# Key parts written in 128 rows, ones spread late, second context loaded early; first exponents after four heads' maxima

**Profiler page.** One profiled execution on the slowest core, in us unless ns is written; L12 is line 12 of the kernel. 1 busy time (PEld: TensorE's weight loads), 2 busy tenths in 40 slices (PEclk: granted clock), 3 DMA queues, 4 the chain that ended last, 5 costly groups with the idle time before them and its releaser, 6 DMA issues. The chain is left out here.

```text
span 709.2 us, 14451 instructions; the slowest of 8 cores (703.6 to 709.2 us)
## 1 busy us (share of the span) xinstructions
PE 611.4 (86%) x5125; PEld 372.5 (53%) x5125; DVE 463.1 (65%) x1366; ACT 393.0 (55%) x1005; POOL 139.1 (20%) x197
## 2 busy tenths in 40 slices
PE   5079499999998699999973799999999986996996
PEld 4035255455554366666640255555555544663876
DVE  5268378878785278888876967777777715554122
ACT  3126366767677467777750066665666662772441
POOL 3101100101002067676750001010000004400000
PEclk9669799999999899999985589999999996996998
DMA  4674838169364700000002022713810005200000
GB/s 108 138 172 107 147 86 139 46 138 196 89 144 106 126 1 2 1 1 2 1 2 69 5 64 48 148 24 88 135 24 1 2 2 168 70 1 1 1 1 12
DMA packets 23671, 46.37 MB, mean 65 GB/s; under 512 B 8766, under 2 KB 15046, under 8 KB 22736
## 3 DMA queue, kind: packets, MB, share of 16 engines
q1 hardware_dynamic: 22048, 44.67, 29.7%
q10 hardware_dynamic: 1552, 0.79, 0.5%
HBM read 34.74 MB, written 10.31 MB: 64 GB/s over the span
## 5 line engine op out<-in xcount | busy, mean ns | idle before, releaser
L905 ACT ACTIVATE x_probs<-x_exp_ps 128x400 f32<-128x400 f32 (+1 forms) x384 | 184.1, 506 | 106.2 <-PE x_exp_ps L766 99.6
L740 PE MATMUL x_max_ps<-x_k_st,x_q_st 96*100 96x512 bf16 (+1 forms) x384 | 155.1, 415 | 45.4 <-DMA x_k_st<-x_k_dram 28.2
L971 DVE TENSOR_REDUCE x_max_parts<-x_max_ps 100x1 f32<-100x512 f32 (+1 forms) x192 | 116.2, 652 | 44.6 <-PE x_max_ps L740 42.1
L968 DVE CUSTOM_DVE_ANT_0 x_piece_masked<-x_max_ps,x_mask_q 100x512 bf16<-100x512 f32 (+1 forms) x192 | 118.8, 656 | 38.7 <-PE x_max_ps L740 35.8
L766 PE MATMUL x_exp_ps<-x_q_st,x_k_st 102*128 102x200 bf16 (+1 forms) x768 | 131.1, 254 | 7.4 <-ACT x_probs L905 5.4
L766 PEld LDWEIGHTS x_exp_ps<-x_q_st,x_k_st 102*128 102x128 bf16 (+1 forms) x768 | 70.7, 101 | 65.2 <-ACT x_probs L905 21.0
L740 PEld LDWEIGHTS x_max_ps<-x_k_st,x_q_st 96*100 96x100 bf16 x384 | 49.5, 130 | 96.2 <-issue 31.1
L780 PE MATMUL x_o_ps<-x_probs,x_v 128*18 128x200 f32 x1536 | 84.7, 338 | 1.6 <-ACT x_probs L905 1.6
L762 PE MATMUL x_exp_ps<-x_mask_k,ident_bf 128*128 128x400 bf16 x192 | 65.7, 342 | 3.8 <-ACT x_probs L905 3.7
L653 POOL TENSOR_TENSOR x_k_parts<-x_k_rest,x_k_parts 128x512 bf16<-128x512 f32 (+1 forms) x24 | 26.3, 1100 | 174.1 <-ACT x_k_parts L890 174.1
L1463 ACT ACTIVATE cell_probs<-cell_s_ps,cell_neg_top 100x100 f32<-100x100 f32 x192 | 50.7, 355 | 0.2 <-DVE cell_neg_top L1514 0.2
(11 more groups left out here) (253 smaller groups left out, 945.8 us busy)
## 6 DMA issues: line engine op xcount, KB each, us to landing
x_k_dram<-x_k_parts SPq DMA_DIRECT2D x24, 361.0 KB
x_k_st<-x_k_dram SPq DMA_DIRECT2D x7, 1083.0 KB, 11.1
x_ctx_raw<-in_ctx SPq DMA_DIRECT2D x8, 704.0 KB
x_k_st<-x_k_dram SPq DMA_DIRECT2D x7, 722.0 KB, 15.2
x_k_st<-x_k_dram SPq DMA_DIRECT2D x8, 361.0 KB, 17.1
x_q_st<-x_q_dram SPq DMA_DIRECT2D x42, 50.0 KB, 2.0
moe_w<-in_L_ffn_w SPq DMA_DIRECT2D x1, 2048.0 KB, 10.9
x_k_st<-x_k_dram SPq DMA_DIRECT2D x7, 180.5 KB, 6.1
```

The costliest lines, as they stand in the source:

```text
L740: nc.tensor.matmul(max_ps[i % 3][0:S, 0:w], q_st[r][0:SPLIT, h // 2, (h % 2) * S:(h % 2) * S + S], k_st[r][0:SPLIT, h // 2, c0:c0 + w], st ...
L905: nc.scalar.activation(probs[i % (2 * GROUP)][0:k, :], exp_ps[i % 2][0:k, 0:4 * S], ACT.Exp, scale=SCALE).then_inc(xs.exp_out, 1)
L968: nc.vector.tensor_tensor_reduce(piece_masked[:, i % 2, 0:w], piece, mask_q[:, c0:c0 + w], 1.0, LEAST, ALU.add, ALU.max, max_parts[:, h, j ...
L971: nc.vector.tensor_reduce(max_parts[:, h, j:j + 1], piece, AX_X, ALU.max).then_inc(xs.max_out, 1)
```

**Old kernel.**

| what | us |
|---|---|
| time, median of 3 runs (713.9 to 715.06) | 714.97 |
| the profiled execution: its time / the span of its slowest core | 711.09 / 709.2 |
| TensorE busy in the span | 611.4 (86%) |
| VectorE busy | 463.1 (65%) |
| ScalarE busy | 393.0 (55%) |

**Computes.**

```python
# x (32,100,128); context (32,1444,128); two layers, each: cross-attention, then a small network
def cross_attention(x1, x2, wq, wk, wv, wo):              # 16 heads of 8
    q, k, v = heads(x1 @ wq.T), heads(x2 @ wk.T), heads(x2 @ wv.T)
    dots = einsum('bhnd,bhmd->bhnm', q, k) * 8 ** -0.5    # layer 1: -1e9 where the mask forbids
    return merge(softmax(dots, axis=-1) @ v) @ wo.T

x = x + tanh(g_xattn[0]) * (cross_attention(layernorm(x), ctx, ...) + bo)
x = x + tanh(g_ffn[0]) * cell_ffn(layernorm(x))           # six self-attention nodes
x = x + tanh(g_xattn[1]) * cross_attention(layernorm(x), ctx, mask, ...)
x = x + tanh(g_ffn[1]) * moe_ffn(layernorm(x))            # self-attention, eight experts
```

**Change tried.**

- The key parts lie in device memory as 3 x 128 rows of 1444 (before: 3 x 16 x 8 rows, in the order of the stacked rows), and are read back in six transfers of 16 rows x 8 pairs instead of three. The query parts lie as 128 rows of 3 x 200 and are written in one transfer instead of three.
- The ones in `x_k_st` are spread in three separate transfers, the first behind the first half of the first context's keys, the others behind its second half; before, all three came ahead of the key writes.
- The second context is loaded once the first is transposed, ahead of the key writes; before, behind the reads of the first half. Its nine preparation steps stand in slots 0, 1, 2, 4, ... 14 of the ramp instead of 3, 5, ... 19.
- In each layer's ramp the maxima start in its tenth slot, one a slot, so that 15 are issued ahead of the first exponent product instead of 30; from there two a slot come until the old distance of 30 is reached. The first sequence's first half is split and placed in two portions of four heads, and its exponents go through all keys of heads 0 to 3 and then of heads 4 to 7.

```diff
-        self.k_dram = [nc.dram_tensor(f"x_k_dram{r}", [3, PAIR, PAIRS, SK], BF16).ap() for r in range(3)]
-        self.q_dram = [nc.dram_tensor(f"x_q_dram{r}", [3, PAIR, PAIRS, 2 * S], BF16).ap() for r in range(3)]
+        self.k_dram = [nc.dram_tensor(f"x_k_dram{r}", [3, D, SK], BF16).ap() for r in range(3)]
+        self.q_dram = [nc.dram_tensor(f"x_q_dram{r}", [D, 3, 2 * S], BF16).ap() for r in range(3)]
...
-            sp.dma_start(self.k_dram[n % 3][part].rearrange("r p n -> p r n"), k_parts[:, part, :]).then_inc(self.k_written[n % 3][part], 16)
+            sp.dma_start(self.k_dram[n % 3][part], k_parts[:, part, :]).then_inc(self.k_written[n % 3][part], 16)
...
-    def read_k(self, sp, n, pairs, landed):
-        for first, length in RUNS:
-            sp.dma_start(self.k_st[n % 3][PAIR * first:PAIR * (first + length), pairs, :],
-                         self.k_dram[n % 3][0:length, :, pairs, :].rearrange("a r p n -> (a r) (p n)")).then_inc(landed, 16)
-    def read_k_part(self, sp, n, part, pairs, landed):
-        for j, (_, k_part) in enumerate(PRODUCTS):
-            if k_part == part:
+    def read_k(self, sp, n, pairs, landed, parts=WHOLE_K):
+        for j, (_, part) in enumerate(PRODUCTS):
+            if part in parts:
                 sp.dma_start(self.k_st[n % 3][PAIR * j:PAIR * (j + 1), pairs, :],
-                             self.k_dram[n % 3][part, :, pairs, :].rearrange("r p n -> r (p n)")).then_inc(landed, 16)
+                             self.k_dram[n % 3][part].rearrange("(p r) n -> r p n", r=PAIR)[:, pairs, :]).then_inc(landed, 16)
...
-        for part in range(3):
-            sp.dma_start(self.q_dram[n % 3][part].rearrange("r p n -> p r n"),
-                         self.q_par[:, part, :, :].rearrange("d t q -> d (t q)")).then_inc(self.q_written[n % 3], 16)
+        sp.dma_start(self.q_dram[n % 3], self.q_par[:, :, :, :].rearrange("d a t q -> d a (t q)")).then_inc(self.q_written[n % 3], 16)
...
-                         self.q_dram[r][part].rearrange("r p n -> r (p n)")).then_inc(self.q_in[r], 16)
+                         self.q_dram[r][:, part, :].rearrange("(p r) n -> r p n", r=PAIR)).then_inc(self.q_in[r], 16)
...
+    def spread_ones(self, sp, r):
         sp.wait_ge(self.ones_set, self.ONES)
-        for r, k_st in enumerate(self.k_st):
-            first = 1 if r == 0 else 0
-            sp.dma_start(k_st[SPLIT:FOLD, first:PAIRS, :],
-                         self.k_st[0][SPLIT:FOLD, 0:1, :].to_broadcast([FOLD - SPLIT, PAIRS - first, SK])
-                         ).then_inc(self.ones_in, 16)
+        first = 1 if r == 0 else 0
+        sp.dma_start(self.k_st[r][SPLIT:FOLD, first:PAIRS, :],
+                     self.k_st[0][SPLIT:FOLD, 0:1, :].to_broadcast([FOLD - SPLIT, PAIRS - first, SK])
+                     ).then_inc(self.ones_in[r], 16)
...
+    AHEAD = 15
...
-        RAMP_SPACED = tuple(HALF + 3 + 2 * m for m in range(PREP))
+        RAMP_SPACED = tuple(HALF + k for k in (0, 1, 2, 4, 6, 8, 10, 12, 14))
...
+        order += [("xn", lo + 1), ("q", lo + 1), ("place", lo, 0), ("place", lo, 2)]
...
         def maxima_at(b, s):
+            def issued(t):
+                return max(0, min(AHEAD + t + 1 + max(0, t + 1), t + 1 + LEAD + MAXES // 2))
             t = (b - lo) * SLOTS + s
-            if t < -LEAD:
-                of_half = MAXES // 2
-                pieces = [k for k in range(of_half) if k * (HALF - LEAD) // of_half == t + HALF]
-            else:
-                pieces = [t + LEAD + MAXES // 2]
-            return [(lo + k // MAXES, k % MAXES) for k in pieces if k < B * MAXES]
+            return [(lo + k // MAXES, k % MAXES) for k in range(issued(t - 1), issued(t)) if k < B * MAXES]
+        placed = {-1: (lo, 0), 8: (lo, 2), PLACE: (lo, PAIRS // 2)}
+        split = {-4: (lo, 0), 5: (lo, 2), SPLIT_SLOT: (lo, PAIRS // 2)}
+        for n in range(lo + 1, hi):
+            start = (n - lo) * SLOTS
+            placed.update({start + PLACE - HALF: (n, 0), start + PLACE: (n, PAIRS // 2)})
+            split.update({start + SPLIT_SLOT - HALF: (n, 0), start + SPLIT_SLOT: (n, PAIRS // 2)})
         def placed_at(b, s):
-            n, f = (b, 1) if s < HALF else (b + 1, 0)
-            return (n, f) if s % HALF == PLACE and n < hi else None
+            return placed.get((b - lo) * SLOTS + s)
         def split_at(b, s):
-            n, f = (b, 1) if s < HALF else (b + 1, 0)
-            return (n, f) if s % HALF == SPLIT_SLOT and n < hi else None
+            return split.get((b - lo) * SLOTS + s)
+        def pairs_from(n, p0):
+            return 2 if n == lo and p0 < PAIRS // 2 else PAIRS // 2
+        def split_number(n, p0):
+            before = 2 * n + lo // B
+            return before + p0 // 2 if n == lo else before + 1 + p0 // (PAIRS // 2)
...
-        def of_slot(i):
+        def of_slot(n, i):
             f, s = i // HALF, i % HALF
+            if n == lo and f == 0:
+                return f, s % CH, 2 * (s // CH)
             return f, s // 2, 4 * f + 2 * (s % 2)
+        def needs_place(n, i):
+            if n == lo and i < HALF:
+                return 2 * (i // CH) if i % CH == 0 else None
+            return PAIRS // 2 * (i // HALF) if i % HALF == 0 else None
...
-                    xs.read_k_part(sp, 0, 0, halves[0], xs.half_in)
+                    xs.read_k(sp, 0, halves[0], xs.half_in, (0,))
                     xs.write_k(sp, 0, k_parts, (2,))
                     for part in (1, 2):
                         xs.await_k_written(sp, 0, (part,))
-                        xs.read_k_part(sp, 0, part, halves[0], xs.half_in)
-                    xs.load_ctx(sp, A, 1)
+                        xs.read_k(sp, 0, halves[0], xs.half_in, (part,))
+                    xs.spread_ones(sp, 0)
...
-                    xs.spread_ones(sp)
+                    sp.wait_ge(xs.prep_out, 3)
+                    xs.load_ctx(sp, A, 1)
                     stack_first_k()
                     sp.dma_start(xs.mask_raw[:, :], A["mask_SxS2_bk0"]).then_inc(xs.mask_in, 16)
+                    xs.spread_ones(sp, 1)
+                    xs.spread_ones(sp, 2)
...
+                    if needs_place(n, i) is not None:
+                        pe.wait_ge(misc_out, at_misc[("place", n, needs_place(n, i))] + 1)
+                    if i == 0 and n < 3:
+                        pe.wait_ge(xs.ones_in[r], 16)
...
-                    for i in range(GROUP * w, GROUP * (w + 1), 2):
-                        f, ch, pair0 = of_slot(i)
-                        for tile in range(4):
-                            pair, t = pair0 + tile, tile % 2
+                    for i in range(GROUP * w, GROUP * (w + 1)):
+                        f, ch, pair0 = of_slot(n, i)
+                        for t in range(2):
+                            pair, tile = pair0 + t, (pair0 + t) % 4
                             mm = nc.tensor.matmul(o_ps[32 * tile:32 * tile + 2 * (XD + 1), f * 2 * S:(f + 1) * 2 * S],
                                                   v[n % 3][:, ch, 2 * pair:2 * pair + 2, :].rearrange("k h d -> k (h d)"),
-                                                  probs[(i + tile // 2) % (2 * GROUP)][:, t * 2 * S:(t + 1) * 2 * S],
+                                                  probs[i % (2 * GROUP)][:, t * 2 * S:(t + 1) * 2 * S],
                                                   start=(ch == 0 and f == 0), stop=(ch == CH - 1), skip_group_check=True)
...
                     else:
                         nc.vector.tensor_reduce(max_parts[:, h, j:j + 1], piece, AX_X, ALU.max).then_inc(xs.max_out, 1)
-                def split_max(n, f):
+                def split_max(n, p0):
                     chain = chains["top"]
-                    chain.begin(2 * n + f)
-                    h0, p0 = XH // 2 * f, PAIRS // 2 * f
-                    heads, pairs = slice(h0, h0 + XH // 2), slice(p0, p0 + PAIRS // 2)
-                    dve.wait_ge(xs.max_out, n * MAXES + (f + 1) * MAXES // 2)
+                    chain.begin(split_number(n, p0))
+                    end = p0 + pairs_from(n, p0)
+                    heads, pairs = slice(2 * p0, 2 * end), slice(p0, end)
+                    dve.wait_ge(xs.max_out, n * MAXES + 2 * end * len(COLS))
                     chain.link(nc.vector.tensor_reduce(top[:, heads], max_parts[:, heads, :], AX_X, ALU.max))
                     def by_pairs(ap):
```

More of the change, by code:

```diff
@@ L216 @@
 PRODUCTS = ((0, 0), (0, 1), (0, 2), (1, 0), (1, 1), (2, 0))
-RUNS = ((0, 3), (3, 2), (5, 1))
 WHOLE_K = (0, 1, 2)
@@ L271, in __init__ @@
         self.ones_set = sem("ones_set")
-        self.ones_in = sem("ones_in")
+        self.ones_in = [sem(f"ones_in{r}") for r in range(3)]
         self.k_in = [sem(f"k_in{r}") for r in range(3)]
@@ L373, in write_q @@
         sp.wait_ge(self.q_out, n + 1)
-        for part in range(3):
-            sp.dma_start(self.q_dram[n % 3][part].rearrange("r p n -> p r n"),
```

(47 more changed lines are left out.)

**After the run.** Slower: a run takes 1.1% more time than it did.

| | before | after |
|---|---|---|
| time, median of 4 (us) | 714.43 (713.69 to 715.06) | 722.34 (718.97 to 725.04) |
| ratio after / before | | 1.0114, 95% interval 1.0088 to 1.0140 |
| profiled execution: time / span of the slowest core | 711.09 / 709.2 | 718.97 / 717.0 |
| median span of the eight cores, same executions | 707.5 | 713.7 |

What follows compares the result with a forecast made beforehand. The prediction took both ramps to be bound by waits, not a busy engine; gains of about 16 us in layer 0 and 2 in layer 1, nothing elsewhere, gave 715 - 18 = 697 us, between 690 and 706.

Steps and rivals of the forecast that it cites:

- 16 in layer 0: Layer 0's ramp: gain about 16 us, the doubled slots ending near 70 where the stall before ended at 86.16.
- 2 in layer 1: Layer 1's ramp: gain about 2 us, first exponent near 400, five early, with half given back by the doubled slots.
- bound by waits, not by a busy engine: Both layers' ramps, where the change acts: waits set the time, such as TensorE's 19.13 and 9.08 us idle in layer 0.
- The early first exponents: Start of the exponentials: first exponent product in layer 0 at about 45 instead of 60, in layer 1 near 400.
- Fifteen slots at some 1.5 us: Layer 0 after the first exponent: eighteen postponed maxima return two a slot, fifteen slots at 1.5 us, three at 0.9.
- not half: Layer 1 after the first exponent: the doubled slots give back half of the early start, leaving about 2 us.
- The keys of the second context, some 17 us sooner ready ... then no longer stop anything: Layer 0: the second context's keys come some 17 us sooner, so TensorE's 9.08 us stall before 86.16 disappears.
- My way to a slower kernel: Short-row reads and query pieces double landing times, keys are waited for, doubled slots outweigh the early start: about 719; slower 0.03.
- Nothing behind either ramp to change: The rest of the kernel after each layer's ramp: no change in time, so only the ramps' 18 us count.

**Why the prediction was wrong.**

I forecast 697 us, 18 us faster: 16 in layer 0, 2 in layer 1. The kernel took 722.34, 7.9 us slower than the kernel before. On the median core layer 0 ended 2.3 us later than before, and layer 1, from its first maximum to its last exponential, took 203.2 us instead of 200.6.

**The main cause of the slower kernel, which the prediction did not see.** The change orders the exponents of the first half of each layer's first sequence by groups of four heads. The products with the values then use two column groups of TensorE (blocks of 32 output partitions) instead of four, and a group of sixteen matmuls takes 1.53 us instead of 0.88. Six such groups a layer are 3.9 us (6 x 0.65), in slots in which TensorE was busy 98% of the time already. The prediction put this term at nothing and started from ramps "bound by waits, not by a busy engine"; the slots behind layer 1's ramp are not. Two column groups alone, put into the kernel before, made it 0.84% slower (717.25 us beside 711.56; of these 6 us 2.8 lie in layer 1, and the rest is not fully traced); the change with four groups was only 0.32% slower than before, instead of 1.14%. Layer 1 shows it most cleanly: every kernel measured with two groups took 203.0 to 203.6 us there, every one with four 199.4 to 200.6. The Trainium skill, "TensorE: Matmul & The Clock Gate", part 3 (packing small matmuls), says that matmuls whose outputs start at different 32-partition steps run at the same time in the array; the 1.53 and 0.88 us agree.

**The early first exponents: right in size.** I expected the first exponent product of layer 0 near 45 instead of 60 and of layer 1 near 400 instead of 405. They came at 45.37 and 397.77. The first maximum of layer 0, expected at about 32, came at 34.85.

**"Fifteen slots at some 1.5 us": mis-sized.** After the early start, the maxima put off are made up two a slot. In layer 1 the fifteen slots with two maxima took 1.82 us each ((426.4 - 399.1) / 15) where before they took 1.16. The only prices of a maximum that the prediction names are VectorE's, which is busy 77% there; TensorE pays. To 1.16 us come one more maximum product, 0.40 us by the profile's mean, and the slower values, 0.16 us a slot: 1.72, and 0.1 us is left over. With four groups the slots took 1.64 ((423.2 - 398.6) / 15), nearer to the forecast. With four groups TensorE is busy 89% of these slots and VectorE 84% (medians), so that neither alone sets what is left. But even then the doubled slots give back almost all of the lead, not half: 43.3 us from layer 1's first maximum to slot 18 before, 42.6 with the change on four groups. Starting the exponentials early moves work that TensorE must do anyway from one side of the first exponential to the other.

**"The keys of the second context, some 17 us sooner ready ... then no longer stop anything": false, and with it the 16 us of layer 0.** They let the maxima go on at 85.49 instead of 86.16, and TensorE still waited 4.86 us for them. Layer 0's lead of 13 us was gone before that: some 6 us in a stall at slot 1, where the third context was late (5.28 us idle on TensorE of the slowest core), most of the rest in the slots with two maxima, and at slot 18 layer 0 was 6 us behind. The forecast had these slots end near 70 us; slot 18 came at 82.0.

The second context's parts were ready by 39 us, but their write comes behind the second query's trip through memory in the same queue, and that trip took 15.9 us instead of 6.5. One reason is that the ones of the other two key buffers were queued ahead of it, and ahead of the third context. With these ones moved behind the second context's key reads, the trip took 12.3 us (median; 16.5 with the change, 5.4 before), the second context's first maximum came at 80.8 instead of 85.9, layer 0 ended 5.8 us sooner, and the kernel was 0.47% over before instead of 1.14%. What makes the remaining 7 us of the longer trip was not tried; the query now goes out some 10 us sooner, into a queue that is still moving the first context's keys and the third context. The Trainium skill, "DMA: Bandwidth & Descriptors", rules for kernel authors, says that an outermost dimension under 16 confines a transfer to at most that many engines; the share of 0.3 to 0.6 of the 16 engines while the ones to six partitions were moving agrees. The shorter key write, whose outermost dimension went from 8 to 128, points the same way.

The write in 128 rows did gain 2.6 us (9.48 to 6.90), and the reads in short rows gave up 3.5 (18.93 to 22.48). My way to a slower kernel was that such reads double the landing times; they took a fifth longer, and their part is small, for all of the change except the early exponents measured 1.0006, with layer 0 ending 2.2 us later.

**"Nothing behind either ramp to change".** Nearly: from layer 1's last exponential to the end the median core took 126.2 us against 124.5. In the profiled execution it was mostly the four cores of one die, whose granted clock stood at 0.81 for 9 us between 663 and 675 us and for 5 to 6 us between 689 and 697, while the other die's was at its upper level (1.00, 2.4 GHz). And the slowest core was further from the median than before, also with the early exponents alone (718.5 against 712.2 us over all its executions used, where before had 710.5 against 707.0). What makes single cores lose more there is open; no run was made on it.

Both faults mended in one kernel, four groups and the ones later, gave 709.89 us beside 711.56, ratio 0.9959: of the 18 us forecast some 3 were there to be had in this form. In that kernel the fifteen doubled slots of layer 1 still took 1.73 us each, and the second context's first maximum still came at 80.7 us only, after a wait of 3.1 for its keys (medians); from the issue of the key read to that maximum it took 22.3. A mended kernel with the long-row reads of before was not tried.

**What to carry to other kernels.**

Before work is reordered to start sooner, look at which engine is busy in the slots that receive it, and at what the old order gave for nothing: here the alternation of head pairs kept four column groups of the array filled, and the row for sixteen matmuls, 0.88 us, was the sign of it. A transfer that is moved "late" is still ahead of something: read what stands behind it in its queue, above all if it reaches only a few partitions. And an earlier first result is worth little while the next wait, here that for the second context's keys (85.49 us against 86.16), ends when it did.

**What the hardware showed that I had not expected.**

- Sixteen f32 matmuls of the trace (128x18 weights on 200 columns) take 0.88 us over four column groups and 1.53 us over two, while the median of a single one is 333 ns in both kernels; the group's mean (339 ns after, 338 before) hides it, its busy time (94.0 against 84.7 us) does not.
- A read of the same 2.2 MB led to the first maximum 22.5 us after its issue as six transfers of 2,888-byte rows and 18.9 us after as three with rows eight times as long, although the transfer engines were busy all the time in the first case (share 0.9 or more in every slice of about half a microsecond from 67 to 83 us). Each had a context's load queued behind it.
